# Transformer block, one core: the two output biases are added by GpSimd to the residual rows instead of by matmuls

## What was changed

The bias matmuls and the fp16 bias rows with their preparation go away. Each bias is loaded in fp32, replicated over 128 partitions. GpSimd multiplies it by the gate of the sequence and adds the product to all four tiles of that sequence's residual rows: once for attention, before VectorE adds the first half, and once for the MLP, after the second layernorm has been made from the rows.

```diff
--- before.py
+++ after.py
@@ tiles @@
-        bias_rows = sb("bias_rows", [P, 2, D], F16)
-        ones = sb("ones", [P, P], F16)
+        bias_bc = sb("bias_bc", [P, 2, D], F32)
...
+        gate_bias = r3[:, 3, 1, :].rearrange("p (g d) -> p g d", g=2)
@@ sync: loads @@
-            for g, b_row in ((0, b_out), (1, b2)):
-                for part in (0, 32):
-                    sp.dma_start(bias_raw[part:part + 1, g, :], b_row.rearrange("(a n) -> a n", a=1)).then_inc(small_loaded, 16)
...
                 sp.dma_start(b1_col[:, :], b1.rearrange("(k p) -> p k", p=P)).then_inc(b1_loaded, 16)
+            for g, b_row in ((0, b_out), (1, b2)):
+                sp.dma_start(bias_bc[:, g, :], b_row.rearrange("(a n) -> a n", a=1).to_broadcast([P, D])).then_inc(bias_loaded, 16)
...
                     sp.wait_ge(gates_stored, 16)
-                    sp.wait_ge(bias_ready, 1)
@@ gpsimd @@
-            nc.gpsimd.memset(ones[:, :], 1.0)
-            nc.gpsimd.memset(bias_rows[:, :, :], 0.0)
...
+            def add_attn_bias(b):
+
+                pool.wait_ge(gates_loaded[min(b, 1)], 16 if b == 0 else 16 * (B - 1))
+                pool.wait_ge(bias_loaded, 16 * 2)
+                if b > 0:
+                    pool.wait_ge(attn_bias_ready, b)
+                nc.gpsimd.tensor_tensor(gate_bias[:, 0, :], gates[:, b, 0, :], bias_bc[:, 0, :],
+                                        ALU.mult).then_inc(attn_gate_bias_ready, 1)
+                pool.wait_ge(xr_loaded[min(b, 1)], 16)
+                pool.wait_ge(attn_gate_bias_ready, b + 1)
+                nc.gpsimd.tensor_tensor(x_res[:, b, :, :], x_res[:, b, :, :],
+                                        gate_bias[:, 0, :].unsqueeze(1).to_broadcast([P, QT, D]), ALU.add).then_inc(attn_bias_ready, 1)
+
+            def add_mlp_bias(b):
+
+                if b > 0:
+                    pool.wait_ge(mlp_bias_ready, b)
+                nc.gpsimd.tensor_tensor(gate_bias[:, 1, :], gates[:, b, 1, :], bias_bc[:, 1, :],
+                                        ALU.mult).then_inc(mlp_gate_bias_ready, 1)
+                pool.wait_ge(xn2_ready, b + 1)
+                pool.wait_ge(mlp_gate_bias_ready, b + 1)
+                nc.gpsimd.tensor_tensor(x_res[:, b, :, :], x_res[:, b, :, :],
+                                        gate_bias[:, 1, :].unsqueeze(1).to_broadcast([P, QT, D]), ALU.add).then_inc(mlp_bias_ready, 1)
+
             for j in range(NP + 3):
+                if j == NP + 2:
+                    add_attn_bias(0)
                 pair(j, j % BODY)
+            for b in range(1, B):
+                add_attn_bias(b)
+            for b in range(B):
+                add_mlp_bias(b)
@@ scalar @@
-            def bias_part():
-                act.wait_ge(small_loaded, 16 * 6)
-                act.wait_ge(consts_ready, 1)
-                nc.scalar.activation(bias_rows[0:1, :, :], bias_raw[0:1, :, :], ACT.Copy, scale=WS)
-                nc.scalar.activation(bias_hi[32:33, :, :], bias_raw[32:33, :, :], ACT.Copy, scale=WS).then_inc(bias_hi_ready, 1)
...
-                if early and j == 0:
-                    bias_part()
@@ vector @@
-            def bias_part():
-                dve.wait_ge(bias_hi_ready, 1)
-                nc.vector.scalar_tensor_tensor(out=bias_rows[32:33, :, :], in0=bias_raw[32:33, :, :], scalar=WS,
-                                               in1=bias_hi[32:33, :, :], op0=ALU.mult,
-                                               op1=ALU.subtract).then_inc(bias_ready, 1)
...
-                    dve.wait_ge(xr_loaded[0], 16)
                     dve.wait_ge(gates_loaded[0], 16)
...
                 dve.wait_ge(attn_read, 2 * b + half + 1)
+                if half == 0:
+                    dve.wait_ge(attn_bias_ready, b + 1)
...
                 dve.wait_ge(mlp_read, 2 * b + half + 1)
+                if half == 0:
+                    dve.wait_ge(mlp_bias_ready, b + 1)
...
-            dve.wait_ge(xr_loaded[1], 16)
@@ tensor: attn_out, and mlp_out in the same way @@
-                        pe.wait_ge(bias_ready, 1)
...
-                nc.tensor.matmul(o, ones[:, :], bias_rows[:, 0, :], start=True, stop=False)
                 for h in range(PAIRS):
                     ins = split_product(o, o_hi[:, b, h, tok], o_lo[:, b, h, tok], wout_hi[:, h, :], wout_lo[:, h, :],
-                                        False, h == PAIRS - 1)
+                                        h == 0, h == PAIRS - 1)
...
-                nc.tensor.matmul(o, ones[:, :], bias_rows[:, 1, :], start=True, stop=False)
```

More of the change, by code:

```diff
@@ L135, in dit_block_kernel @@
         bmod_rows = r2_temp[0:B, 2 * T:3 * T].rearrange("p (g d) -> p g d", g=2)
-        bias_raw = r2_temp[:, 3 * T:4 * T].rearrange("p (g d) -> p g d", g=2)
-        bias_hi = r2_temp[:, 4 * T:5 * T].bitcast(F16)[:, 0:2 * D].rearrange("p (g d) -> p g d", g=2)
         cond_sb = r2_temp[0:B, 5 * T:5 * T + COND]
@@ L211, in dit_block_kernel @@
         wrest_ready = sem("wrest_ready")
-        bias_hi_ready = sem("bias_hi_ready")
-        bias_ready = sem("bias_ready")
+        bias_loaded = sem("bias_loaded")
+        attn_gate_bias_ready = sem("attn_gate_bias_ready")
+        attn_bias_ready = sem("attn_bias_ready")
+        mlp_gate_bias_ready = sem("mlp_gate_bias_ready")
+        mlp_bias_ready = sem("mlp_bias_ready")
         dve_chain = sem("dve_chain")
@@ L740, in gate_sums @@
             def gate_sums():
-                dve.wait_ge(small_loaded, 16 * 6)
+                dve.wait_ge(small_loaded, 16 * 2)
                 dve.wait_ge(gates_made, 1)
@@ L1150, in mlp_out @@
                 o = ps_mlp[:, half, t, :]
-                nc.tensor.matmul(o, ones[:, :], bias_rows[:, 1, :], start=True, stop=False)
                 for f in range(FC):
                     ins = split_product(o, h_hi[:, f, tok], h_lo[:, f, tok], w2_hi[:, f, :], w2_lo[:, f, :],
-                                        False, f == FC - 1)
+                                        f == 0, f == FC - 1)
                 if t == 1:
```

## What the kernel has to compute

```python
mod = jax.nn.silu(c) @ W_mod + b_mod
sh_msa, sc_msa, g_msa, sh_mlp, sc_mlp, g_mlp = jnp.split(mod, 6, axis=-1)
# _attention ends with: return out @ W_out + b_out
# _ff is: gelu(x @ W1 + b1) @ W2 + b2
x = x + g_msa * _attention(_modulate(_layernorm(x), sh_msa, sc_msa), W_qkv, W_out, b_out)
x = x + g_mlp * _ff(_modulate(_layernorm(x), sh_mlp, sc_mlp), W1, b1, W2, b2)
```

## Baseline

| what | value |
|---|---|
| time, median of 3 runs (lowest to highest) | 587.69 us (587.53 to 588.94) |
| the profiled execution: its time, its span | 584.72 us, 582.9 us |
| PE, DVE, ACT, POOL busy, share of the span | 83%, 79%, 75%, 49% |
| mean granted TensorE clock | 0.982 of full speed |
| 450 to 475 us: PE, DVE, ACT, POOL busy | 22.72, 15.05, 13.80, 1.28 us |
| 475 to 500 us: PE, DVE, ACT, POOL busy | 25.00, 14.46, 7.69, 0.00 us |
| 500 to 530 us: PE, DVE, ACT, POOL busy | 30.00, 15.91, 9.78, 0.00 us |
| 530 to 565 us: PE, DVE, ACT, POOL busy | 34.36, 18.68, 19.28, 0.00 us |
| bias matmuls, 16 + 16: duration of one, first and last start | 272 ns, 437.3 and 575.7 us |

### One profiled run, no edit

The page is one execution under the profiler, slowest core; times in us unless marked ns, Lnnn a source line. Parts: engine busy times, 40 slices in busy tenths (PEclk is TensorE's granted clock), DMA queues, the critical chain, the costliest instruction groups (busy, mean ns, idle before and its releaser), DMA issues.

```text
span 582.9 us, 10710 instructions
## 1 busy us (share of the span) xinstructions
PE 485.4 (83%) x3402; PEld 248.2 (43%) x3402; DVE 460.0 (79%) x833; ACT 437.4 (75%) x954; POOL 285.6 (49%) x315
## 2 busy tenths in 40 slices
PE   3866888888784877988888888888859899999987
PEld 3232233333331333333333333333328668695936
DVE  5499988999997778899999999999971664465551
ACT  3487899999996889999999999999970352616170
POOL 0185686976768697677547475375642000000000
PEclk9998899999999899899999999999999999999999
DMA  8987779899999479899999999998999001000001
GB/s 278 336 146 144 182 144 163 149 171 176 167 181 177 77 141 159 133 189 182 164 183 176 180 178 180 179 180 171 179 182 259 32 1 37 2 28 8 18 19 38
DMA packets 284452, 82.93 MB, mean 142 GB/s; under 512 B 273380, under 2 KB 282356, under 8 KB 284408
## 3 DMA queue, kind: packets, MB, share of 16 engines
q1 hardware_dynamic: 284408, 82.38, 73.1%
HBM read 13.13 MB, written 2.11 MB: 26 GB/s over the span
## 4 chain that ended last, share of the span: by engine, by line
DVE 35%; PE 31%; issue 17%; ACT 10%; POOL 3%; DMA 2%; SPq 1%; DVEq 0%; ACTq 0%; POOLq 0%
DVE gates L807 21%; DVE neg_max L793 8%; PE ps_scores L1036 4%; ACT r L533 4%; PE ps_scores L945 4%; PE ps_scores L943 4%; PE ps_scores L944 4%; PE ps_vals L1011 3%; ACT ps_scores L523 2%; PE ps_proj L943 2%; PE ps_proj L944 2%; PE ps_proj L945 2%; POOL r L433 2%; PE ps_vals L943 1%; PE ps_vals L944 1%
## 5 line engine op out<-in xcount | busy, mean ns | idle before, releaser
L807 DVE SCALAR_TENSOR_TENSOR gates<-ps_scores,recip,r 128x512 f16<-128x512 f32 x256 | 176.7, 742 | 8.2 <-ACT r L533 8.0
L523 ACT ACTIVATE ps_scores<-ps_scores,neg_max 128x512 f32<-128x512 f32 x256 | 172.1, 683 | 10.2 <-DVE neg_max L793 9.8
L533 ACT ACTIVATE r<-ps_scores,recip 128x512 f16<-128x512 f32 x256 | 159.5, 707 | 16.7 <-DVE recip L799 16.4
L793 DVE TENSOR_REDUCE neg_max<-ps_scores 128x2 f32<-128x1024 f32 x128 | 153.1, 1212 | 16.1 <-PE ps_scores L1036 15.9
L1036 PE MATMUL ps_scores<-r 64*128 64x512 f16 x768 | 105.9, 384 | 59.2 <-DVE gates L807 53.7
L1011 PE MATMUL ps_vals<-r,v_hi 128*64 128x512 f16 x512 | 92.0, 397 | 5.9 <-ACT r L542 3.4
L1036 PEld LDWEIGHTS ps_scores<-r 64*128 64x128 f16 x768 | 28.2, 94 | 126.3 <-DVE gates L807 95.9
L405 POOL TENSOR_TENSOR r<-r 128x512 f16<-128x512 f32 x62 | 71.6, 1155 | 5.0
L403 POOL CAST r<-r 128x512 f16<-128x512 f32 x62 | 38.3, 617 | 68.3 <-DVE r L782 34.6
L523 ACT ACTIVATION_READ_ACCUMULATOR ps_scores<-ps_scores,neg_max 128x1 f32 x256 | 59.0, 230 | 0.0
L1011 PEld LDWEIGHTS ps_vals<-r,v_hi 128*64 128x64 f16 x512 | 30.8, 112 | 53.2 <-issue 27.3
(11 more groups left out here) (130 smaller groups left out, 891.7 us busy)
## 6 DMA issues: line engine op xcount, KB each, us to landing
r<-in_L_cond_W_qkv_dram SPq DMA_DIRECT2D x2, 1152.0 KB, 8.9
r<-in_x_dram SPq DMA_DIRECT2D x4, 512.0 KB, 4.3
r<-in_L_cond_W_dram SPq DMA_DIRECT2D x2, 1024.0 KB, 13.1
r<-r SPq DMA_TRANSPOSE x128, 3.4
r<-gates SPq DMA_TRANSPOSE x128, 3.4
out_dram<-wqkv SPq DMA_DIRECT2D x8, 256.0 KB, 2.2
wqkv<-in_x_dram SPq DMA_DIRECT2D x1, 1536.0 KB, 9.0
r<-in_L_cond_W_mod_dram SPq DMA_DIRECT2D x1, 1024.0 KB, 6.3
```

The source lines that it names most:

```text
L523: e = nc.scalar.activation(made[:, h, :], made[:, h, :], ACT.Exp, bias=neg_max[:, qt, h:h + 1], accum_out=sums[:, m % 2, qt, h:h + 1])
L533: ins = nc.scalar.activation(probs_hi[:, qt, h, :], ps_scores[slot(m, qt)][:, h, :], ACT.Copy, scale=recip[:, qt, h:h + 1])
L793: nc.vector.tensor_reduce(neg_max[:, qt, :], ps_scores[slot(m, qt)][:, :, :], AX.X, ALU.max, negate=True).then_inc(max_ready, 1)
L807: ins = nc.vector.scalar_tensor_tensor(out=probs_lo[:, qt, h, :], in0=ps_scores[slot(m, qt)][:, h, :], scalar=recip[:, qt, h:h + 1], in1=p ...
```

## On the chip

The edit cost 0.87% of the run time.

| what | before | after |
|---|---|---|
| median | 586.98 us (7 runs) | 591.61 us (589.46 to 592.91, 7 runs) |
| ratio to before | 1 | 1.0087, 95% interval 1.0056 to 1.0119 |
| the profiled execution: time, span | 584.72 us, 582.9 us | 589.46 us, 587.8 us |
| first residual multiply of VectorE starts | 448.55 us | 443.73 us |
| from there to the end of the span | 134.35 us | 144.07 us |

The kernel became slower by 0.87%, some 5 us. The profiled execution of the changed kernel is its fastest, so the traces are used for lengths of stretches and the ratio for the size of the effect.

A forecast was written before the change was run, and what follows sets the result against it. It took VectorE's chain to bound the early stage and TensorE most of the time after the attention loop. Its terms, -1.7 - 2.6 + 1.8 = -2.5 us, gave about 585.2 us, range 583.7 to 587.6.

The forecast's parts named there:

- The early stage: Before the attention loop: dropping the fp16 bias splitting shortens VectorE's chain, 1.7 us off.
- TensorE, 2.6 us off for about 24 matmul slots: After the attention loop: about 24 of 32 dropped bias matmuls lie where TensorE sets the pace, 0.109 us each.
- The wait at the first residual: VectorE's first residual add waits for GpSimd's product and addition; the second half starts late, 1.8 us on the chain.
- The later GpSimd passes have several us of slack each; I charge nothing.: GpSimd's bias passes after the first residual: slack of several us each, so no cost.
- The strongest way to the other side: GpSimd and VectorE overlaps lose 0.3 us in some ten places, early gain absorbed: 589.5 us; slower by over 0.3%: 0.08.

## Looking back

### Why the prediction was wrong

The forecast was 585.2 us, 2.5 us off, and faster with a chance of 0.60. Measured: 591.61 us, a ratio of 1.0087 (1.0056 to 1.0119).

**The main cause.** GpSimd's long passes over on-chip rows stop small VectorE instructions on on-chip tensors in the first MLP layernorm. That chain took 2.6 us before the change and 10.2 us after it, 7.6 us more, and all later work stands behind it. It isn't a wait for data: six such passes put into the kernel before, on idle memory, with nobody waiting for them, stretched the same chain to 8.3 us and made that kernel slower by 1.25% (0.61 to 1.89%). With the passes for sequences 1 to 3 held back until the layernorm was done the chain took 2.6 us again, and the ratio to before fell from 1.0087 to 1.0008 (0.9983 to 1.0032).

**The early stage, 1.7 us off.** The step was that dropping the bias splitting takes its stretch out of VectorE's chain. In the trace the next reciprocal starts 1.9 us earlier, much as forecast, and all four profiled executions without the splitting in the changed kernel's loop won 1.8 us between the second and the third pair of heads. At the end of the kernel it isn't resolved: the kernel before with the splitting alone left out had a ratio of 0.9992 (0.9966 to 1.0019), and the end of the loop differs by up to 4.2 us between executions with the same loop.

**TensorE, 2.6 us off for about 24 matmul slots.** This held. Where TensorE sets the pace, from VectorE's normalising pass of the second sequence to that of the fourth, each sequence is 0.87 to 0.88 us shorter, which is 8 slots of 0.109 us. The last sequence is 0.87 us shorter too where the clock was full in both executions, and the stretch between the normalising passes of the first two 0.11 us in the kernel without bias work: 2.7 us in all. The changed kernel without any bias work of GpSimd took 582.72 us, ratio 0.9938, 3.6 us off, against 4.3 us for both terms together.

**The wait at the first residual, 1.8 us on.** Right in mechanism, a little small: 2.3 us in the trace of the changed kernel, 2.4 us with that wait as the only bias work. GpSimd's 256-column product took 0.73 us where 0.55 us had been put, and the 1,024-column addition 2.35 us instead of 2.2.

**"The later GpSimd passes have several us of slack each; I charge nothing."** This is the step that failed. The slack was real for the data: no later wait of VectorE for GpSimd shows in the trace. It also covered three of VectorE's adds in the later sequences, which a pass stretched from 0.69 us to between 2.25 and 2.35 us: those sequences took as long as in the kernel without bias work (32.38 and 32.20 us against 32.39 and 32.19). But a pass was taken to cost only whoever needs its result. It also costs whoever wants to run certain instructions on on-chip tensors at that time. The strongest way to the other side named this slowing, and priced it in the wrong unit: 0.3 us of mutual slowing in some ten places, from one large add. The price is not a share of the stopped instruction's work but the remainder of the pass. An instruction of 0.16 us took up to 2.25 us, and in a chain of eleven dependent ones three fell to a long pass and three to a short one (0.65 us).

The signs of it stood in the trace before the change. That large add and the very instruction of the bias splitting are two of them; the timeline of both engines:

```profile
40.01 1.15 POOL L405 TENSOR_TENSOR v_lo<-r,v_hi 128x512 f16<-128x512 f32 x1
40.03 1.68 DVE L786 SCALAR_TENSOR_TENSOR bias_rows<-r 1x512 f16<-1x512 f32 x1
...
449.10 0.61 POOL L443 CAST r<-r 128x512 f16<-128x512 f32 x1 [9.24 <-ACT r L542]
...
449.28 0.98 DVE L870 SCALAR_TENSOR_TENSOR wqkv<-r,wqkv 128x512 f32<-128x512 f32 x1
```

The cast ends at 449.71 us and the add 0.55 us later; GpSimd's subtraction ends at 41.16 us and the bias splitting 0.55 us later. Both of VectorE's read two on-chip tensors, and 0.55 us is nearly the whole of the 0.69 us that the add takes alone. So some 1.1 of the 1.7 us that the forecast took off for the bias splitting were such a wait for a pass. A third sign is in the early stage, around the first layernorm statistics; the timeline of both engines again:

```profile
49.54 1.64 POOL L385 TENSOR_TENSOR wqkv<-r,wqkv 128x768 f16<-128x768 f32 x1
...
50.63 0.57 DVE L673 TENSOR_SCALAR var<-mv 128x4 f32<-128x4 f32 x1
...
51.81 1.16 POOL L405 TENSOR_TENSOR v_lo<-r,v_hi 128x512 f16<-128x512 f32 x1
...
51.98 1.01 DVE L695 SCALAR_TENSOR_TENSOR newton<-newton,var 128x4 f32<-128x4 f32 x1
```

The small instruction that took 0.16 us elsewhere took 1.01 us here, and ends at 52.99 us, where GpSimd's pass ends (51.81 + 1.16 = 52.97 us); an earlier one of 4 columns ends at 51.20 us with the pass from 49.54 us (51.18 us). The loop hid the rule, since VectorE's large subtractions there read PSUM for one of their inputs: all 186 that began beside a busy GpSimd kept their 0.74 to 0.75 us. Small size alone isn't it either: 66 reciprocals of 2 columns, with one on-chip input, began beside a busy GpSimd and kept their 0.14 to 0.17 us.

The Trainium skill, SBUF — State Buffer (SBUF is the on-chip memory), section "Who interferes with whom", states that a VectorE instruction with two SBUF inputs contends with a GpSimd instruction that reads SBUF, and that in the 2-port modes whoever issues first has the shared pair of ports for the whole instruction and the other blocks. The trace agrees: the instruction with two on-chip inputs at 454.66 us took 2.25 us, and one with a single input and constants at 451.44 us took 2.10 us, both to the end of a pass that had begun before them. Which mode the second ran in, no row shows.

**The clock.** Behind 10.43 us of idle TensorE the granted clock was 0.61 and 0.50 in the stretches 455 to 460 and 460 to 465 us, the lower of its two levels (1.2 GHz) in the second; the eight transposes took 1.97 us instead of 1.09, and nine matmuls started 0.21 us apart. From VectorE's normalising pass of the first sequence to that of the second it took 25.82 us, in the kernel without bias work 24.87 us, a difference of 0.95 us that is put down to this; no run has it alone. It follows from the main cause and is not one of its own. The forecast had no such term, as it had no such idle time. One thing stays open: the six other executions of the changed kernel had a mean granted clock of 0.969 to 0.971, against 0.978 in the profiled one, and took 1.4 to 3.5 us longer; where they lost it, no trace shows.

By the traces GpSimd's bias work cost 2.3 + 7.6 + 0.95 us, 10.8 us from the first residual multiply to the end; by the times 8.7 us (ratio 1.0087 against 0.9938, each good to about 0.3%). Less the 3.6 us that the removal gave, the 5 us remain. What part of the 4.1 us between the kernel with held passes and the one without bias work is the wait and what part is the displaced blocking is known from the traces alone (2.3 and 2.9 us), where their sum comes out larger than the difference of the medians.

### What to carry to other kernels

Before giving an idle GpSimd work on on-chip rows, list VectorE's instructions that may run at the same time and ask of each what it reads: one that takes PSUM and one on-chip tensor went on here, one with two on-chip tensors, or a small tensor-with-constant one from and to on-chip rows, waited for the rest of the pass. A chain of many tiny dependent instructions was the worst company for a 2.3 us pass, so hold the passes until it is over, and count the places that they move to: here holding them brought the time back to that of the kernel before and not below it. The idle share of an engine is no measure of what its work costs the others; the ends of neighbouring instructions of both engines in one timeline are.

### What the runs showed of the hardware

- A VectorE instruction of 4 columns took 0.16 us alone and up to 2.25 us beside a GpSimd addition of 1,024 fp32 columns, and ended within 0.02 us of it. Which rows the pass worked on made no difference. Those stopped had two on-chip inputs, or one and constants.
- A VectorE add or subtraction of 512 columns with two on-chip inputs (0.69 us alone) that began with 0.4 us or more of a GpSimd instruction still to run ended 0.54 to 0.55 us behind it, whether it had met a cast of 0.61 us or a pass of 2.6 us.
- These kept their time beside GpSimd: a multiply of PSUM by the gates (0.68 us during an addition of 1,024 columns), `bn_stats` from one on-chip tensor (0.41 us at 448.47 us, while GpSimd's subtraction ran from 447.63 to 449.12 us), and reciprocals of 2 columns (0.14 to 0.17 us).
- GpSimd waits in its turn where VectorE has started first: its addition took 2.34 us beside the small instructions, 2.61 us where a VectorE subtraction of 512 columns was under way, and 2.88 us where a VectorE add of 0.69 us had begun 0.03 us before it.
- A GpSimd product of 256 fp32 columns took 0.73 us and an addition of 1,024 took 2.35 us.
- TensorE's granted clock fell near the end of the last sequence in four of seven profiled executions, worth 1.6 us. Kernels with the same code there to the last instruction are on both sides, and so is the idle time of 2.17 us before it.
